# A four-layer decoder on one core: softmax sums on ScalarE, two small products on VectorE, and a new order of turns

## The diff under test

The maximum is no longer subtracted on VectorE: it is scaled to a bias, and ScalarE takes the exponentials of each of a job's four blocks straight from PSUM and sums them in the same instruction. The first inversion step, products with the identity, becomes an addition of two halves on VectorE, with a mask that picks from the other side of the diagonal. The mixture of the five paths is summed by two reductions on VectorE instead of ten products with the identity on TensorE, and lies in SBUF instead of PSUM. FILL_C (259 entries before, 235 after) and the turns of all four engines are replaced.

```diff
-    for m in (1, 2, 4, 8, 16):
+    for m in (2, 4, 8, 16):
         c[f"up{m}"] = (i64 // (2 * m) == j64 // (2 * m)) & ((j64 // m) % 2 == 1) & ((i64 // m) % 2 == 0)
+    c["low1"] = (i64 // 2 == j64 // 2) & (i64 % 2 == 1) & (j64 % 2 == 0)
...
# scalar_l2_cross
-                A.wait_ge(*st.dve.at(f"{d.name}.below"))
-                A.activation(d.buf, d.buf, ACT.Exp, scale=D2 ** -0.5).then_inc(*st.act.up(f"{d.name}.exps"))
+                A.wait_ge(*st.dve.at(f"{d.name}.most"))
+                for h in range(4):
+                    A.activation(d.blocks[:, h, :], d.bank[:, h * P:(h + 1) * P], ACT.Exp, scale=D2 ** -0.5,
+                                 bias=d.most[:, h:h + 1], accum_out=d.total[:, h:h + 1]).then_inc(
+                        *st.act.up(f"{d.name}.exps" if h == 3 else None))
...
# vector_l2_cross
-                V.tensor_reduce(d.most, scores, AX, ALU.max).then_inc(*v.up(f"{d.name}.most"))
-                yield
-                V.wait_ge(*v.at(f"{d.name}.most"))
-                V.tensor_tensor(d.blocks, scores, bc(d.most, 2, P), ALU.subtract).then_inc(*v.up(f"{d.name}.below"))
+                V.tensor_reduce(d.most, scores, AX, ALU.max).then_inc(*v.up(f"{d.name}.top"))
+                yield
+                V.wait_ge(*v.at(f"{d.name}.top"))
+                V.tensor_scalar(d.most, d.most, -D2 ** -0.5, None, ALU.mult).then_inc(*v.up(f"{d.name}.most"))
...
# vector_l2_cross_aside
                 V.wait_ge(*st.act.at(f"{d.name}.exps"))
-                V.tensor_reduce(d.total, d.blocks, AX, ALU.add).then_inc(*v.up(f"{d.name}.total"))
-                yield
-                V.wait_ge(*v.at(f"{d.name}.total"))
                 V.reciprocal(d.total, d.total).then_inc(*v.up(f"{d.name}.inverse"))
...
# Delta
-                self.mixed = ps[:, 0, 0:ST]
+                self.mixed = ar[:, 5632:5888]
...
# tensor_l3_attention
-            T.wait_ge(*v.at(f"{k}.pairs"))
-            products(f"{k}.up0", 2, d.up[0], lambda rows, n: cc("ident32")[rows, :])
-            yield
...
-            for j in range(TS):
-                yield
-                T.wait_ge(*v.at(f"{k}.parts{j}"))
-                for c in range(5):
-                    o = 640 * j + P * c
-                    m = T.matmul(d.mixed[:, j * P:(j + 1) * P], lhsT=ident, rhs=d.pr[:, o:o + P], start=(c == 0),
-                                 stop=(c == 4))
-            m.then_inc(*p.up(f"{k}.mixed"))
-            yield
...
# scalar_l3_attention
-            A.wait_ge(*p.at(f"{k}.mixed"))
+            A.wait_ge(*v.at(f"{k}.mixed"))
...
# vector_l3_attention
-            mask(0, "up1", "pairs")
+            mask(0, "low1")
...
-            V.wait_ge(*p.at(f"{k}.up0"))
-            V.tensor_tensor(d.pc, d.bank[2], dd8, ALU.mult).then_inc(*v.up())
+            V.wait_ge(*v.now())
+            V.tensor_tensor(d.pc, d.up[0][:, :, 0:32], d.up[0][:, :, 32:64], ALU.add).then_inc(*v.up())
+            yield
+            V.wait_ge(*v.now())
+            V.tensor_tensor(d.pc, d.pc, dd8, ALU.mult).then_inc(*v.up())
...
-                                ALU.mult).then_inc(*v.up(f"{k}.parts{j}"))
+                                ALU.mult).then_inc(*v.up())
+            yield
+            V.wait_ge(*v.now())
+            for j in range(TS):
+                V.tensor_reduce(d.mixed[:, j * P:(j + 1) * P], d.pr[:, 640 * j:640 * j + 640].rearrange(
+                    "p (c n) -> p n c", c=5), AX, ALU.add).then_inc(*v.up(f"{k}.mixed" if j else None))
...
-        FILL_C = ("022110000000000000000000000003300000000000010000331551111101122222220022244400000000000003000000"
...
+        FILL_C = ("222222221100000000000000042200000000000000000000000000000000000000000000000000000000001111111144"
...
-            "tensor": (21, 14, 20, 21, 20, 11, 24, 10, 51, 50, 21, 24, 21, 20, 24, 20, 74, 51, 30, 11, 20, 11, 20, 11,
...
+            "tensor": (21, 20, 21, 20, 54, 11, 34, 10, 51, 50, 21, 24, 21, 20, 24, 20, 74, 31, 34, 11, 30, 21, 20, 11,
...
```

More of the change, by code:

```diff
@@ L2718, in pool_part_c @@
                 yield from pool_l3_ffn(st)
-        FILL_C = ("022110000000000000000000000003300000000000010000331551111101122222220022244400000000000003000000"
-            "000000000100331111111111111000011244456663322222200000000003300000000000000000110000111111111111"
-            "1000011244466000222000000000000000000000011111110111111111150000333")
-        TURNS_C = {
-            "tensor": (21, 14, 20, 21, 20, 11, 24, 10, 51, 50, 21, 24, 21, 20, 24, 20, 74, 51, 30, 11, 20, 11, 20, 11,
[32 rows of a table removed]
-            "scalar": (10, 21, 10, 31, 30, 11, 10, 31, 30, 21, 10, 13, 10, 21, 13, 10, 21, 10, 13, 12, 13, 11, 13, 10,
[16 rows of a table removed]
-            "vector": (20, 21, 10, 21, 10, 21, 10, 11, 20, 51, 40, 21, 10, 21, 40, 81, 70, 11, 20, 31, 10, 23, 10, 13,
[32 rows of a table removed]
-            "pool": (31, 30, 51, 50, 111, 110, 61, 60, 31, 30, 51, 50, 51, 50, 111, 110, 61, 60, 81, 30, 51, 100,
-                111, 110, 61, 60, 81, 30, 51, 100, 111, 170, 61, 30, 31,),
+        FILL_C = ("222222221100000000000000042200000000000000000000000000000000000000000000000000000000001111111144"
+            "775115511110000004222112222266610000000000000113003333333333300000000000000000000000000000000000"
+            "000000000000000000000003311111111111111411500000042221122222666100000000000001130044444333330000"
+            "000000000000000000000000000000000000000000000000000000331111111111111141150000004222112222266610"
+            "000000000000113000022233333000000000000000000000000000000000000000000000000000000000033111111111"
+            "1111141150000004222")
+        TURNS_C = {
+            "tensor": (21, 20, 21, 20, 54, 11, 34, 10, 51, 50, 21, 24, 21, 20, 24, 20, 74, 31, 34, 11, 30, 21, 20, 11,
[33 rows of a table added]
+            "scalar": (11, 10, 11, 10, 31, 30, 11, 10, 31, 30, 21, 10, 13, 10, 11, 13, 12, 11, 10, 12, 13, 10, 12, 11,
[16 rows of a table added]
+            "vector": (21, 20, 11, 10, 11, 10, 21, 10, 11, 20, 51, 40, 21, 10, 21, 40, 81, 70, 11, 20, 31, 10, 23, 20,
[31 rows of a table added]
+            "pool": (21, 20, 11, 10, 51, 160, 111, 60, 61, 30, 31, 50, 51, 50, 51, 110, 111, 60, 61, 30, 31, 50, 51,
+                50, 51, 110, 111, 60, 61, 30, 31, 50, 51, 50, 51, 110, 111, 60, 61, 30, 31,),
         }
```

## The program it belongs to

```python
# layer 2, context attention (latents = normed x; x = context)
dots = jnp.einsum('bhid,bhjd->bhij', q, k) * scale
attn = jax.nn.softmax(dots, axis=-1)
out = jnp.einsum('bhij,bhjd->bhid', attn, v)
# layer 3, delta rule
attn = jnp.where(strict, -(kb @ sw(k)), 0.0)
T = jnp.linalg.inv(jnp.eye(chunk, dtype=q.dtype) - attn)
u = T @ v
w = T @ kb
...
paths = jnp.stack([short_fir, medium_fir, long_fir, delta_path, v], axis=3)
probs = probs * (1.0 - jnp.sum(eps, -1, keepdims=True)) + eps
o = jnp.einsum('blhp,blhpd->blhd', probs, paths)
o = o * jax.lax.rsqrt(jnp.mean(o * o, -1, keepdims=True) + 1e-05) * norm_w
```

## Where the time went without the edit

| | before |
|---|---|
| median of the runs | 1472.35 us (1467.7 to 1477.01) |
| the profiled execution: time, span | 1465.13 us, 1463.7 us |
| granted TensorE clock, mean | 0.971 |
| TensorE busy (share of the span) | 1343.2 us (92%) |
| VectorE busy | 1049.5 us (72%) |
| ScalarE busy | 625.9 us (43%) |
| GpSimd busy | 132.5 us (9%) |
| chain that ended last | TensorE 46%, VectorE 14%, ScalarE 3% |

### One profiled run, no edit

The page is one execution under the profiler, slowest core; times in us unless marked ns, Lnnn a source line. Parts: engine busy times, 40 slices in busy tenths (PEclk is TensorE's granted clock), DMA queues, the critical chain, the costliest instruction groups (busy, mean ns, idle before and its releaser), DMA issues.

```text
span 1463.7 us, 42480 instructions
## 1 busy us (share of the span) xinstructions
PE 1343.2 (92%) x18676; PEld 1175.2 (80%) x18676; DVE 1049.5 (72%) x2983; ACT 625.9 (43%) x1269; POOL 132.5 (9%) x275
## 2 busy tenths in 40 slices
PE   4799998999986799998979999889999988999986
PEld 3688887888843599897869999778988877998975
DVE  5966799768778587566778666677866668765666
ACT  4344564346558445333325433324533333542322
POOL 3111111111110000100000000100000000010000
PEclk9899999999987899999989999999999999999999
DMA  4000000000041100000000000000000000000001
GB/s 155 2 2 2 2 3 1 3 2 2 3 188 36 75 2 1 2 4 2 2 2 1 1 3 3 2 2 1 1 3 3 2 1 2 2 1 3 3 2 30
DMA packets 6520, 20.29 MB, mean 14 GB/s; under 512 B 2240, under 2 KB 4288, under 8 KB 5696
## 3 DMA queue, kind: packets, MB, share of 16 engines
q1 hardware_dynamic: 6336, 17.58, 3.3%
HBM read 16.53 MB, written 1.05 MB: 12 GB/s over the span
## 4 chain that ended last, share of the span: by engine, by line
PE 46%; DVE 14%; ACT 3%; POOL 1%; issue 1%; DVEq 0%
PE PS L2214 6%; PE PS L2075 6%; PE PS L1787 4%; PE PS L1821 4%; PE PS L1800 4%; PE PS L1832 3%; PE PS L2085 3%; DVE X L2592 2%; PE PS L1812 2%; PE PS L609 1%; PE PS L516 1%; PE PS L2524 1%; POOL SC L508 1%; DVE AR L2585 1%; DVE xn L497 1%
## 5 line engine op out<-in xcount | busy, mean ns | idle before, releaser
L2214 PE MATMUL PS<-AR,PA 64*64 64x256 f32 (+46 forms) x2624 | 112.5, 298 | 2.0 <-issue 1.1
L2075 PEld LDWEIGHTS PS<-AR 64*64 64x64 f32 x3072 | 105.0, 136 | 6.0 <-issue 1.9
L2075 PE MATMUL PS<-AR 64*64 64x32 f32 (+1 forms) x3072 | 108.8, 220 | 0.4 <-issue 0.2
L505 POOL TENSOR_SCALAR SC<-mv 128x2 f32<-128x2 f32 x72 | 16.0, 222 | 983.7 <-DVE mv L493 983.1
L2214 PEld LDWEIGHTS PS<-AR,PA 64*64 64x64 f32 x2624 | 88.1, 132 | 8.2 <-issue 3.6
L516 PE MATMUL PS<-CC 128*128 128x128 f32 x628 | 94.4, 293 | 0.0
L516 PEld LDWEIGHTS PS<-CC 128*128 128x128 f32 x628 | 84.8, 205 | 2.7 <-issue 0.7
L1787 PE MATMUL PS<-kvt,WC 128*128 128x128 f32 x512 | 67.9, 277 | 2.6 <-ACT kvt L1839 2.0
L1800 PE MATMUL PS<-kvt,AR 128*128 128x128 f32 x512 | 68.0, 277 | 0.9 <-ACT AR L1845 0.8
L1821 PE MATMUL PS<-WC,AR 128*128 128x128 f32 x512 | 67.6, 276 | 0.4 <-ACT AR L1859 0.4
L1832 PE MATMUL PS<-AR 128*128 128x256 f32 x256 | 66.2, 384 | 0.6 <-ACT AR L1856 0.5
(11 more groups left out here) (537 smaller groups left out, 3339.8 us busy)
## 6 DMA issues: line engine op xcount, KB each, us to landing
WC<-in_cw SPq DMA_DIRECT2D x1, 5438.5 KB, 15.6
PA<-in_fd SPq DMA_DIRECT2D x1, 2624.0 KB, 9.3
PA<-in_stat SPq DMA_DIRECT2D x2, 1280.0 KB, 12.0
CC<-in_const SPq DMA_DIRECT2D x1, 1065.0 KB, 8.1
out<-X SPq DMA_DIRECT2D x1, 1024.0 KB, 5.1
PA<-in_aw SPq DMA_DIRECT2D x1, 975.0 KB, 11.4
AR<-in_raw SPq DMA_DIRECT2D x1, 832.0 KB, 8.1
AR<-in_intw SPq DMA_DIRECT2D x1, 576.0 KB, 9.0
```

The costliest lines, as they stand in the source:

```text
L2075: m = T.matmul(ps[rows, bank, n * width:(n + 1) * width], lhsT=lhs[rows, n, :], rhs=rhs(rows, n), start=True, stop=True)
L2214: m = T.matmul(out_[:, :, first:SEQ], lhsT=FD[rows, tap:tap + 64], rhs=d.vp[rows, :, first + 1 - shift:SEQ + 1 - shift], start=starts, sto ...
```

## Forecast, written ahead of the run

TensorE was taken to bound the second part; mixture 19.8, first inversion step 8.8 and fill 7.2 us make 35.8 us off it. With 5 us taken off the gain, 1472 - 36 + 5 = 1441 us, between 1408 and 1474.

## Timing with the edit

Change in run time: +1.2%.

| | before | after |
|---|---|---|
| median of the runs | 1467.84 us (1464.83 to 1477.01) | 1487.21 us (1480.88 to 1495.61) |
| the profiled execution: span | 1463.7 us | 1484.5 us |
| granted TensorE clock, mean | 0.971 | 0.966 |
| TensorE busy | 1343.2 us (92%) | 1369.9 us (92%) |
| VectorE busy | 1049.5 us (72%) | 1007.4 us (68%) |

The kernel became slower: the ratio of the times is 1.012, with a 95% interval of 1.0094 to 1.0147. One line ahead of the prediction has to be put right: the new FILL_C has 499 entries, not 235. The row of fill products nearly doubled.

The account below looks back on a forecast made before the run.

Parts of the forecast that it names:

- 5 us for whatever the turns might add: Second part, TensorE: 5 us taken off the gain, as new turns may add standing and removed fill may leave holes.
- The step that failed: Second part: TensorE sets the pace, busy 977.8 of the last 1063 us, so products leaving it come off the end.
- The mixture's term: Mixture on VectorE: two reductions of 640 elements for each of eight rounds, about 822 ns each; TensorE loses 19.8 us.
- The term for the fill: Second part, TensorE: fill products fall from 259 to 235, and 24 fewer save 7.2 us.
- four exponentials with their sums: Softmax on ScalarE: four replace one of 631 ns, at most 1.9 us more per job, 121 us in all.
- The rival that I had named: TensorE stands for half the added 1.9 us in 64 jobs: 61 us back, about 1497 us; chance of slower 0.09.
- VectorE would stay below TensorE: Second part: VectorE loses some 87 us and gains roughly 25 us, so it stays less busy than TensorE.

## Looking back

### Why the prediction was wrong

I had forecast 1441 us, between 1408 and 1474, and the kernel after takes 1487.21, which is 1.012 times the kernel before (1.0094 to 1.0147).

The main cause of the outcome is that the change took products off TensorE and made it wait longer than those products had taken. In the second part of the program (from 480 us on) TensorE runs products other than fill for 22.7 us less (852.5 to 829.8 us), and is without one, standing or running fill alone, for 43.6 us more (131.2 to 174.8). Of the added waiting 29.0 us lie at the three borders between rounds (from the last feed-forward product of one round to the first context attention product of the next), and 16.1 inside the rounds.

The borders are the work of the new order of turns. It brings both streams to the end of a round together, so that a round no longer starts while the last one ends, and the borders grew from 17.3 to 83.1 us, 37 us of it products that had stood inside the rounds. Sorting the old kernel's turns by round, with no other change, made its borders 79.6 us long and the kernel 69 us slower (1540.67 us); some 33 us of that are the same products taking longer, at a mean clock of 0.939 for 0.971. In the new turns the borders stayed at 81 to 83 us when the softmax, the mixture or both were put back, and with all new operations in the old turns they were 18.3 us long. I had allowed 5 us for whatever the turns might add.

The waiting does not come from the order alone. With all three new operations in the old turns and the old fill, the kernel took 1502.08 us, 33 more than before, and TensorE was without a product for 172.8 us, nearly as long as in the kernel after, but inside the rounds. From there the new turns win 15 us. So for the new operations they are the better order, and they do not win enough.

The step that failed was the claim that TensorE sets the pace of the whole second part, so that 28.6 us of its products (the mixture's 19.8, the first inversion step's 8.8) come off the end. They did leave TensorE, and the groups are gone. But busy time was read as a bound over all stages, and part of it is fill that runs while TensorE waits for VectorE and ScalarE. In the kernel after, TensorE has nothing but 9.49 us of fill while VectorE makes a mixture, and at a border it stands 5.75 us for a normalisation. All three new operations in the old turns, with the old fill, did not gain 28 us; they lost 33. With the mixture alone put back on TensorE the loss was 6 (1477.87 us), so 24 to 27 us of it are the mixture on VectorE.

The mixture's term itself was mis-sized: I took 822 ns for each of its reductions from an elementwise product over 640 elements. They took 1256 ns, and ScalarE waited 21.2 us in all for them before it could square the mixed values at the end of the delta layer.

The term for the fill was a plain misreading of the diff. I counted 24 fill products fewer and took off 7.2 us; there are 240 more, and their busy time rose from 78.0 to 142.1 us. It is also the wrong kind of term. Without any of them the kernel took 1530.2 us, 43 more, and the mean granted clock fell from 0.966 to 0.903: most of the fill lies where TensorE would wait, and holds its clock. The Trainium skill, "TensorE: Matmul & The Clock Gate", section "Loop structure matters more than you think", says that a loop with a long wait for a DMA before every product lets TensorE go cold. The waits here are for other engines, and the trace agrees, with 0.903 against 0.966.

What held: four exponentials with their sums cost ScalarE at most 1.9 us more a job (2.28 us for 0.63, 1.65 more), and ScalarE has room for it. The rival that I had named, TensorE standing for that in every job, did not come: with the old softmax in the new turns the kernel took 1489.08 us, no less. That the rival's total of 1497 us lies near the measured time is chance. That VectorE would stay below TensorE held too (700.9 us against 1004.4 from 400 us on), and was worth nothing by itself.

One thing stays open: what the old operations would take in the new turns. Putting the mixture back there needs a new step on TensorE, and in both forms tried, with the full fill around it and with less, its products came on top of the waits and shortened none (1508.38 and 1520.51 us). Nor was a kernel tried with the new turns' shorter rounds and the old overlap at the borders. So the 69 us show what a lost overlap costs the old kernel, not what could be had back in the new one.

### What to carry to other kernels

Before counting what leaves the busiest engine, cut the span into its stages and ask in each what the engine's busy time is made of: fill, or products that a next step waits for. Only the latter can come off the end. When an order of work is sought anew, compare the borders between rounds with the rounds themselves, since a round can get shorter while the kernel gets longer, and count in each the time without a product, since work that moves from one to the other is neither gain nor loss. And count a list in a diff by its entries before it becomes a term of a sum.

### What the runs showed of the hardware

A reduction of 640 elements down to 128, five at a time and 128 elements apart, takes 1256 ns; one of 1024 neighbouring elements takes 1212 to 1222 in this kernel, one of 512, from PSUM, takes 688, and an elementwise product over 640 takes 820. An estimate along the line between 512 and 1024 gives some 820 ns for 640 neighbouring elements. The rows are of the kernel after, VectorE in order of time around 910 us, the second with two of the strided ones:

```profile
907.78 1.22 DVE L2246 TENSOR_REDUCE SC<-AR 128x32 f32<-128x1024 f32 x1 [1.80 <-ACT AR L2232]
...
918.48 2.42 DVE L2475 TENSOR_REDUCE AR<-AR 128x128 f32<-128x640 f32 x2
```

The Trainium skill, "SBUF — State Buffer", section "Door 1: The DMA port swizzle (why `[64,N]` ≈ `[32,N]`)", notes that reads which move on to another 16-byte line with each element pay for it. That agrees with 1256 ns against 820, but no run here parts the stride from the short axis of five, nor from the greater number of results.

ScalarE's sum beside an exponential is an instruction of its own, 214 ns for each, more than half of the 376 ns that the exponential of 128 takes.
